# Attention on one core: the turned scores handed over head by head instead of in pairs

## The chip, the cores and the metric

The kernel runs on one core of a Trainium2 chip. The metric is the device time of one execution in microseconds; before the change the median of three runs is 1089.24 us (1088.88 to 1089.26).

## The reference, cut to what matters

The program is a stack of four blocks over 8 sequences of 256 tokens with 256 features: a state space mixer with a feed-forward part, a small mixture of low rank experts, causal attention, and a mixture of 64 experts. The change lies in the third, which is this (16 heads of 16 features):

```python
q = split_heads(x @ Wq + bq)
k = split_heads(x @ Wk + bk)
v = split_heads(x @ Wv + bv)
scores = jnp.einsum('bhqd,bhkd->bhqk', q, k) / jnp.sqrt(jnp.float32(dk))
scores = jnp.where(causal[None, None], scores, -jnp.inf)
attn = jax.nn.softmax(scores, axis=-1)
out = jnp.einsum('bhqk,bhkd->bhqd', attn, v)
return out.transpose(0, 2, 1, 3).reshape(b, n, d) @ Wo + bo
```

## The kernel before, in words

The 2048 tokens are worked through in 4 rounds of 512 tokens (two sequences), r = 0 to 3, with the last block's experts in a tail behind them. Each engine has its own hand written program, and semaphores are the only order between engines. Within a round the attention has 16 pairs of heads (two sequences of 16 heads).

Scores are computed twice. The first scores, `("S", n)`, queries by keys, serve only for the maximum of each row: TensorE (`scores`, L1376) multiplies them on top of a mask (L1388), VectorE takes the maxima (`maxima`, L2369, two reductions at L2376), and once in four pairs TensorE turns the maxima (`turn_maxima`, L1421, at L1426) and VectorE writes them into the queries (`keep_maxima`, L2380, at L2386), so that the second scores come out with the maximum already taken off. The second scores, `("ST", k)`, are the turned ones, keys by queries. ScalarE takes their exponential out of PSUM into `prT[k % 6]` (L1720), GpSimd sets to zero what lies above the diagonal of each head (`keep_causal`, L1816, at L1824), and TensorE multiplies the result with the values (`add_o`, L1429, at L1443 and L1446). `outputs` on VectorE (L2390) turns and scales what comes out, and `project_o` (L1451) multiplies with Wo.

A step of the loop at L1465 is one call `scores(n, n - LAG)` with LAG = 5: the first scores of pair n and the second scores of pair k = n - 5, so steps 0 to 4 have first scores alone, 5 to 15 both, 16 to 20 second ones alone. Each head is a product of 32 rows of the array. A pair n sits in two of the four strips of 32 rows, by the parity of n, and pair n - 5, of the other parity, in the other two. Each head has two products in each kind of scores: L1402 (128 columns) and L1405 (256 columns) for the first, L1413 (256 columns) and L1416 (128 columns) for the second. They are f32, and each shows as two matmuls in the trace. Around them in a step stand, in this order: `add_o` for pairs far behind (dictionary `add_at`), the masks, the products, and, after some steps, `turn_maxima` (steps 4, 8, 12, 16), a projection of queries or keys (steps 4 to 7, L1348), `project_o(0)` (step 17) or transposes for the next round (steps 18 and 19, L971).

PSUM has 8 banks. A plan made ahead gives every use of a bank a number, and each bank has two semaphores, one counted up when it is full and one when it is drained. The first scores use two neighbouring banks at a time, 6 and 7 or 2 and 3 in turn (4 and 5 for pairs 0 and 2). The second scores use banks 4 and 5 for each pair up to 13 and for 15, and banks 2 and 3 for pairs 12 and 14: one pair of banks, which TensorE can fill again only when ScalarE has read it. A pair of banks is counted as one use, on its even bank:

```python
pe.wait_ge(*plan.drained(("NM", k // 4), r))
pe.wait_ge(*plan.before(("ST", k), r))
```

stand ahead of all products of the step, one activation of 128x768 drains both banks, and GpSimd waits for that before the first of its two selects.

ScalarE's loop (L1716) also carries three copies of queries or keys (after k = 0, 1, 2) and the copies of the next round's transposed input (after k = 13, 14, at L1533). GpSimd's program in this part is: selects for k = 0 to 13, one power (`rs`, L1752, for the norm of the first two tiles), selects for 14 and 15, three more powers. VectorE's loop is at L2409: `outputs`, `keep_maxima`, `maxima`, in this order within a step.

Of the kernel before, what the change touches and what calls it, by code (L numbers as in the profile page):

```python
# [6 lines left out]
ACT = mybir.ActivationFunctionType  # L7
# [103 lines left out]
def sandwich(nc, A, out):  # L111
    with ExitStack() as ctx:
# [186 lines left out]
        for r in range(ROUNDS):  # L299
# [66 lines left out]
            for k in range(APAIRS):  # L366
                plan.use(("ST", k), 2 if k > 11 and k % 2 == 0 else 4, r)
# [663 lines left out]
        def _(pe):  # L1031
# [103 lines left out]
            for r in range(ROUNDS):  # L1135
# [240 lines left out]
                def scores(n, k):  # L1376
# [14 lines left out]
                    if k is not None:  # L1391
                        bt, ct, et, heads_t = of_pair(k)
                        ot = bt * SEQ
                        ST = pair_banks(("ST", k))
                        pe.wait_ge(*plan.drained(("NM", k // 4), r))
                        pe.wait_ge(*plan.before(("ST", k), r))
                    for half_of_keys in range(2):
                        if n is not None:
                            for i, (h, rows) in enumerate(heads):
                                qh, kh = qT[e][rows, c, o:o + SEQ], kT[e][rows, c, o:o + SEQ]  # L1400
                                if half_of_keys == 0:
                                    pe.matmul(S[:, i, 0:P], qh[:, 0:P], kh[:, 0:P], start=False, stop=False,  # L1402
                                              skip_group_check=True)
                                else:
                                    mm = pe.matmul(S[:, i, P:TRI], qh[:, P:SEQ], kh[:, 0:SEQ], start=False,  # L1405
                                                   stop=True, skip_group_check=True)
                            if half_of_keys == 1:
                                mm.then_inc(plan.fills(("S", n)), 1)
                        if k is not None:
                            for i, (h, rows) in enumerate(heads_t):  # L1410
                                qh, kh = qT[et][rows, ct, ot:ot + SEQ], kT[et][rows, ct, ot:ot + SEQ]
                                if half_of_keys == 0:
                                    pe.matmul(diagonals_apart(ST[:, i, :]), kh[:, 0:P], qh[:, 0:SEQ], start=True,  # L1413
                                              stop=False, skip_group_check=True)
                                else:
# [1130 lines left out]
```

## Time and profile before

| | before |
|---|---|
| median of 3 runs | 1089.24 us |
| the profiled execution | 1088.81 us |
| its span, first to last instruction | 1087.1 us |
| TensorE busy | 1003.4 us (92%) |
| VectorE busy | 783.4 us (72%) |
| ScalarE busy | 548.1 us (50%) |
| GpSimd busy | 393.3 us (36%) |

The span is what the traces show; the 1.7 us between span and execution lie around it. The busy shares are means over very different stages. The attention part of a round lasts some 45 us of about 245, four times over, and only the chain of waits and the timeline of that part say what ends last there. Matmuls are pipelined and their ends are modelled, so for TensorE the starts are what to read.

### The profile page before, as it was taken

How to read it: one execution, taken by the hardware profiler on the slowest of the kernel's cores; microseconds unless marked ns; L12 is line 12 of the kernel's file. 1: busy time of each engine (PE TensorE's matmuls, PEld its weight loads, DVE VectorE, ACT ScalarE, POOL GpSimd, SP SyncE). 2: the span in 40 equal slices, each digit the busy share in tenths (PEclk: the TensorE clock that was granted, in tenths of full speed). 3: DMA queues.
4: the chain of work that ended last, by engine and by line, in shares of the span. 5: the costliest groups of instructions: out<-in, count | busy, mean ns of one | idle time of the engine just before them, and what ended most of it. 6: DMA issues, size and time to landing. Idle time of an engine off the chain costs nothing.

```text
span 1087.1 us, 22200 instructions
## 1 busy us (share of the span) xinstructions
PE 1003.4 (92%) x8288; PEld 612.8 (56%) x8288; DVE 783.4 (72%) x1763; ACT 548.1 (50%) x1178; POOL 393.3 (36%) x605
## 2 busy tenths in 40 slices
PE   6999899889999999989999999989999999899776
PEld 3455546654545666654555666655455666657542
DVE  4889725778889755778889756779888636677425
ACT  3888620346888321446888321446888311531302
POOL 3476301132676011132666011132766101131752
PEclk9999999999999999999999999999999999999978
DMA  6899500003445000003444000004445804005667
GB/s 222 291 293 316 157 1 20 1 2 101 146 140 143 2 1 20 20 2 111 137 147 136 1 1 20 20 2 126 132 137 168 180 1 117 20 2 155 190 216 290
DMA packets 74746, 113.84 MB, mean 105 GB/s; under 512 B 6167, under 2 KB 64542, under 8 KB 73744
## 3 DMA queue, kind: packets, MB, share of 16 engines
q1 hardware_dynamic: 71952, 104.63, 31.6%
q0 software_dynamic: 1536, 3.60, 1.1%
q10 hardware_dynamic: 1152, 4.19, 1.0%
q8 instruction: 66, 1.08, 0.4%
q14 instruction: 40, 0.33, 0.1%
HBM read 93.60 MB, written 19.40 MB: 104 GB/s over the span
## 4 chain that ended last, share of the span: by engine, by line
PE 64%; DVE 14%; ACT 8%; issue 7%; POOL 4%; DMA 2%; SPq 1%; DVEq 0%; POOLq 0%; ACTq 0%
PE bank L991 25%; PE bank L1088 5%; PE bank L1181 4%; PE bank L1300 3%; DVE hf L1926 3%; PE bank L1198 2%; PE bank L1103 2%; PE bank L1004 2%; DMA x<-cum_dram 2%; PE bank L1348 2%; PE bank L1402 2%; PE bank L1405 1%; DVE nmax L2376 1%; POOL rs L1752 1%; PE bank L1360 1%
## 5 line engine op out<-in xcount | busy, mean ns | idle before, releaser
L991 PE MATMUL bank<-uT,w_in 128*128 128x512 f32 (+1 forms) x584 | 272.9, 607 | 3.9 <-DVE hf L1940 3.3
L1926 DVE SCALAR_TENSOR_TENSOR hf<-bank,conv_w,hf 128x510 f32<-128x510 f32 (+2 forms) x224 | 162.5, 744 | 34.4 <-ACT nmax L1599 20.1
L991 PEld LDWEIGHTS bank<-uT,w_in 128*128 128x128 f32 (+1 forms) x584 | 102.7, 188 | 124.0 <-issue 92.4
L1752 POOL TENSOR_TENSOR rs<-ve,half 128x2 f32<-128x2 f32 x56 | 38.9, 695 | 273.4 <-DVE ve L2079 273.2
L1582 ACT ACTIVATE hf<-bank,conv_b,conv_w 128x512 f32<-128x512 f32 x128 | 99.2, 775 | 51.3 <-PE bank L991 50.9
L991 PE MATMUL bank<-uT,w_gu 128*128 128x512 f32 x224 | 98.5, 594 | 0.0
L1181 PEld LDWEIGHTS bank<-hf 64*64 64x64 f32 x2048 | 74.1, 133 | 36.9 <-issue 31.5
L1181 PE MATMUL bank<-hf 64*64 64x128 f32 (+3 forms) x2048 | 88.2, 304 | 7.3 <-POOL hf L1815 3.2
L1560 ACT ACTIVATE xc<-bank 128x512 f32<-128x512 f32 x44 | 26.3, 597 | 104.1 <-PE bank L991 77.0
L2376 DVE TENSOR_REDUCE nmax<-bank 128x2 f32<-128x256 f32 (+1 forms) x128 | 65.0, 553 | 17.7 <-PE bank L1405 15.8
L991 PEld LDWEIGHTS bank<-uT,w_gu 128*128 128x128 f32 x224 | 42.5, 191 | 47.7 <-issue 47.2
L1815 POOL TENSOR_TENSOR hf<-hf,yg 128x506 f32<-128x506 f32 x52 | 65.8, 1266 | 2.4 <-issue 2.4
L1798 POOL TENSOR_TENSOR x<-x,late_keys 128x256 f32<-128x256 f32 x64 | 46.5, 748 | 48.3 <-DMA x<-cum_dram 48.3
L2195 DVE TENSOR_TENSOR turned_p<-dec,bank 128x768 f32<-128x768 f32 x64 | 58.6, 947 | 4.4 <-ACT dec L1639 3.6
L1940 DVE SCALAR_TENSOR_TENSOR hf<-bank,conv_w,hf 128x508 f32<-128x508 f32 x80 | 59.7, 747 | 2.8
L1088 PE MATMUL bank<-uT_moe,w_sgu 128*128 128x256 f32 x256 | 57.7, 380 | 0.0
L1300 PE MATMUL bank<-w_dn,hf 128*128 128x256 f32 x256 | 55.9, 379 | 0.0
L1541 ACT ACTIVATE uT<-bank 128x256 f32<-128x256 f32 x24 | 7.9, 381 | 92.4 <-PE bank L982 92.4
L1088 PEld LDWEIGHTS bank<-uT_moe,w_sgu 128*128 128x128 f32 x256 | 48.6, 191 | 10.2 <-issue 4.3
L1300 PEld LDWEIGHTS bank<-w_dn,hf 128*128 128x128 f32 x256 | 48.8, 190 | 8.2 <-issue 1.9
L2222 DVE TENSOR_TENSOR hf<-xc,bank 128x512 f32<-128x512 f32 x32 | 22.0, 687 | 39.9 <-PE bank L991 35.3
L1824 POOL TENSOR_SCALAR_AFFINE_SELECT turned_p<-turned_p 128x256 f32<-128x256 f32 x48 | 19.5, 429 | 82.0 <-ACT turned_p L1720 82.0
(356 smaller groups left out, 2161.1 us busy)
## 6 DMA issues: line engine op xcount, KB each, us to landing
hf<-cum_dram SPq DMA_DIRECT2D x32, 384.0 KB, 3.5
dec<-cum_dram SPq DMA_DIRECT2D x32, 384.0 KB, 3.9
tmp<-cum_dram SPq DMA_DIRECT2D x32, 384.0 KB, 3.6
x<-cum_dram SPq DMA_DIRECT2D x32, 384.0 KB, 4.0
y_dram<-xf SPq DMA_DIRECT2D x16, 512.0 KB, 6.2
w_in<-in_w_in SPq DMA_DIRECT2D x1, 3584.0 KB, 11.5
w_in<-in_w_egu SPq DMA_DIRECT2D x6, 512.0 KB, 10.6
w_in<-y_dram ACTq DMA_DIRECT2D x5, 512.0 KB, 9.4
```

The costliest lines, as they stand in the source:

```text
L991: mm = pe.matmul(plan[key][0:n, :], w[:, k, cols], uT[:, k, :], start=k == 0, stop=k == DC - 1)
L1088: mm = pe.matmul(plan.of(key, d)[:, i * HALF:(i + 1) * HALF], w_sgu[:, k, o + i * P:o + (i + 1) * P], uT_moe[:, k, j * HALF:(j + 1) * HALF ...
L1181: return pe.matmul(cb[keys, e, first:(SEQ, TRI)[j // 2]], B[:, o + j * KEYS:o + (j + 1) * KEYS], C[:, o + j * KEYS:o + SEQ], start=True, s ...
L1300: mm = pe.matmul(plan[("F", j)][:, i * D:(i + 1) * D], hf[:, f, t * P:(t + 1) * P], w_dn[:, f, :], start=f == 0, stop=f == FF // P - 1)
L1582: act.activation(dst, plan[key][:, :], ACT.Identity, bias=conv_b[:, j:j + 1], scale=conv_w[:, j, TAPS - 1:TAPS]).then_inc(tap0.sem, 1)
L1752: pool.tensor_tensor(rs[:, cols], ve[:, cols], half[:, cols], ALU.pow).then_inc(rstd_ready.sem, 1)
L1798: pool.tensor_tensor(diagonal, diagonal, late_keys[:, :].unsqueeze(1).broadcast_to([P, 2, P]), ALU.add).then_inc(masked.sem, 1)
L1815: pool.tensor_tensor(x, x, last_product, ALU.add).then_inc(conv_sum.sem, 1)
L1926: ins = dve.scalar_tensor_tensor(d, x, conv_w[:, j, TAPS - 1 - s:TAPS - s], d, ALU.mult, ALU.add)
L1940: dve.scalar_tensor_tensor(d, x, conv_w[:, j, TAPS - 1 - s:TAPS - s], d, ALU.mult, ALU.add)\
L2195: dve.tensor_tensor(sc[g % 4], dec[:, d:d + 2, :], both_cb[g % 2][:, :, 0:TRI], ALU.mult).then_inc(plan.drains(("CB", p, b)), 1)
L2376: ins = dve.tensor_reduce(nmax[:, n // 4 % 2, i, col:col + 33:32], S[:, :, cols], AX.X, ALU.max, negate=True)
```

## The change

The second scores become two uses in place of one: `("ST", k, 0)` on the even bank and `("ST", k, 1)` on the odd one, each with its own full and drained counts. The bank numbers stay. TensorE waits for each bank just ahead of the first product into it, and the order of the products within a step is new: today all heads' first halves and then all second halves, after the change first-scores head 0, turned head 0 first product, first-scores head 1, turned head 0 second product, and then the same with the second halves of the first scores and with turned head 1. ScalarE has two activations of 128x384 in place of one of 128x768, each with a wait of its own, and GpSimd waits for each head ahead of its select. The wait for the maxima (`NM`) still stands ahead of the whole step. Every sum and every exponential is the same.

```diff
             for k in range(APAIRS):
-                plan.use(("ST", k), 2 if k > 11 and k % 2 == 0 else 4, r)
+                for x in range(2):
+                    plan.use(("ST", k, x), (2 if k > 11 and k % 2 == 0 else 4) + x, r)
...
-                        ST = pair_banks(("ST", k))
                         pe.wait_ge(*plan.drained(("NM", k // 4), r))
-                        pe.wait_ge(*plan.before(("ST", k), r))
-                    for half_of_keys in range(2):
...
+                    def part_of_scores(i, part):
+                        h, rows = heads[i]
+                        qh, kh = qT[e][rows, c, o:o + SEQ], kT[e][rows, c, o:o + SEQ]
+                        if part == 0:
+                            return pe.matmul(S[:, i, 0:P], qh[:, 0:P], kh[:, 0:P], start=False, stop=False,
+                                             skip_group_check=True)
+                        return pe.matmul(S[:, i, P:TRI], qh[:, P:SEQ], kh[:, 0:SEQ], start=False, stop=True,
+                                         skip_group_check=True)
+
+                    def part_of_turned(x, part):
+                        h, rows = heads_t[x]
+                        ST = plan.of(("ST", k, x), r)
+                        qh, kh = qT[et][rows, ct, ot:ot + SEQ], kT[et][rows, ct, ot:ot + SEQ]
+                        if part == 0:
+                            pe.wait_ge(*plan.before(("ST", k, x), r))
+                            pe.matmul(diagonals_apart(ST), kh[:, 0:P], qh[:, 0:SEQ], start=True, stop=False,
+                                      skip_group_check=True)
+                        else:
+                            pe.matmul(ST[:, P:SEQ], kh[:, P:SEQ], qh[:, P:SEQ], start=False, stop=True,
+                                      skip_group_check=True).then_inc(plan.fills(("ST", k, x), r), 1)
+
+                    for part in range(2):
+                        for i in range(2):
+                            if n is not None:
+                                mm = part_of_scores(i, part)
+                            if k is not None:
+                                part_of_turned(part, i)
+                    if n is not None:
+                        mm.then_inc(plan.fills(("S", n)), 1)
...
                 for k in range(APAIRS):
-                    act.wait_ge(*plan.full(("ST", k), r))
                     if k >= 6:
                         act.wait_ge(*plan.full(("OT", (k - 6) // 2), r))
-                    act.activation(prT[k % 6], pair_banks(("ST", k))[:, :, 0:TRI], ACT.Exp)\
-                        .then_inc(plan.drains(("ST", k)), 1)
+                    for x in range(2):
+                        act.wait_ge(*plan.full(("ST", k, x), r))
+                        act.activation(prT[k % 6][:, x, :], plan.of(("ST", k, x), r)[:, 0:TRI], ACT.Exp)\
+                            .then_inc(plan.drains(("ST", k, x), r), 1)
...
                     for k in ks:
-                        pool.wait_ge(*plan.drained(("ST", k), r))
-                        settle(pool)
                         for i in range(2):
+                            pool.wait_ge(*plan.drained(("ST", k, i), r))
+                            settle(pool)
                             x = prT[k % 6][:, i, 0:SEQ].rearrange("p (b n) -> p b n", n=P)
                             pool.affine_select(x, x, pattern=[[0, 2], [1, P]], base=0, channel_multiplier=-1,
                                                compare_op=ALU.is_ge, fill=0.0).then_inc(causal.sem, 1)
```

## Rows read from the trace of the kernel before

**Rows 1.** The page, its first part: busy us, share of the span, instructions.
```profile
PE 1003.4 (92%) x8288; PEld 612.8 (56%) x8288; DVE 783.4 (72%) x1763; ACT 548.1 (50%) x1178; POOL 393.3 (36%) x605
```

**Rows 2.** Chain that ended last, round 1, steps 13 to 17: start, us, what.
```profile
472.36 0.82 ACT dec L1720
473.18 0.14 issue
473.31 0.38 PE bank L1402 x2
...
474.33 0.82 ACT dec L1720
...
476.25 1.02 DVE nmax L2376 x2
...
478.67 0.81 DVE hf L2386 x2
...
479.52 0.70 PE bank L1413 x4
```

**Rows 3.** The same chain, steps 18 to 20 and the end of the attention.
```profile
484.05 0.60 ACT turned_p L1720
...
484.76 0.84 ACT uT L1533 x2
...
488.05 0.82 ACT dec L1720
...
489.02 0.77 POOL dec L1824 x2
489.79 0.67 POOL rs L1752
...
490.55 0.75 DVE xf L2111 x2
...
491.34 0.66 PE bank L971 x4
```

**Rows 4.** Timeline, first products of steps 9 to 12: start, us, instruction, [idle before, releaser].
```profile
463.12 0.38 PE L1402 MATMUL bank<-sz,hf 32*128 32x128 f32 x2 [0.18 <-DVE hf L2386]
...
465.10 0.38 PE L1402 MATMUL bank<-yg,hf 32*128 32x128 f32 x2 [0.47 <-ACT dec L1720]
...
467.08 0.38 PE L1402 MATMUL bank<-yg,hf 32*128 32x128 f32 x2 [0.25 <-ACT hf L1720]
...
469.05 0.38 PE L1402 MATMUL bank<-sz,hf 32*128 32x128 f32 x2 [0.46 <-ACT turned_p L1720]
```

**Rows 5.** Timeline of TensorE, the products of step 13 and what follows them.
```profile
471.33 0.38 PE L1402 MATMUL bank<-sz,hf 32*128 32x128 f32 x2 [0.18 <-DVE hf L2386]
471.34 0.48 PE L1413 MATMUL bank<-hf,sz 32*128 32x256 f32 x2
...
471.88 0.38 PE L1416 MATMUL bank<-hf,sz 32*128 32x128 f32 x3
...
472.19 0.30 PE L1446 MATMUL bank<-dec,v_pad 128*32 128x128 f32 x2
```

**Rows 6.** Timeline, steps 2 and 3, two steps with first scores alone.
```profile
450.20 0.35 PE L1402 MATMUL bank<-yg,hf 32*128 32x128 f32 x2
...
450.21 0.29 PE L1388 MATMUL bank<-mask_keys,mask_rows 32*128 32x64 bf16 x8
...
450.34 0.36 PE L1402 MATMUL bank<-yg,hf 32*128 32x128 f32 x4
...
450.50 0.38 PE L1405 MATMUL bank<-yg,hf 32*128 32x256 f32 x2
```

**Rows 7.** Groups by line and shape on ScalarE: xcount | busy, mean ns | idle before.
```profile
L1560 ACT ACTIVATE xc<-bank 128x512 f32<-128x512 f32 x44 | 26.3, 597 | 104.1 <-PE bank L991 77.0 <-PE bank L1088 25.6 <-PE bank L1004 1.4
L1720 ACT ACTIVATE dec<-bank 128x768 f32<-128x768 f32 x32 | 25.9, 810 | 25.7 <-PE bank L1416 25.6
...
L1541 ACT ACTIVATE uT<-bank 128x256 f32<-128x256 f32 x24 | 7.9, 381 | 92.4 <-PE bank L982 92.4
```

More of the change, by code:

```diff
@@ L1393, in scores @@
                         ot = bt * SEQ
-                        ST = pair_banks(("ST", k))
                         pe.wait_ge(*plan.drained(("NM", k // 4), r))
-                        pe.wait_ge(*plan.before(("ST", k), r))
-                    for half_of_keys in range(2):
[L1398 to L1415, printed above, removed]
-                                    mm = pe.matmul(ST[:, i, P:SEQ], kh[:, P:SEQ], qh[:, P:SEQ], start=False,
-                                                   stop=True, skip_group_check=True)
-                            if half_of_keys == 1:
-                                mm.then_inc(plan.fills(("ST", k)), 1)
```

## The prediction

> **What bounds the kernel now.** I read the page first. TensorE is busy for 92% of the span and ScalarE for 50% [rows 1], so a change that lengthens ScalarE's work can pay only where TensorE stands still for it. The chain that ended last says where that is. In the middle of the attention (steps 9 to 16) a step is a loop between two engines: products, then the exponential (0.82 us), then 0.14 us until TensorE goes on, 1.97 us in all (472.36 to 474.33), of which 0.95 to 0.97 go by without a product [rows 2]. Every fourth step another engine ends last: VectorE, with maxima at 476.25, then outputs, then the maxima kept at 478.67, which lets step 17 start at 479.52 [rows 2]. Step 9 and step 13 start behind VectorE in the same way [rows 4, 5]. At the end of the attention the chain runs through ScalarE (exponential of pair 13, and behind it the copies for the next round), the exponential of pair 15, the two selects on GpSimd, a power, and the norm on VectorE, behind which TensorE goes on into the next round at 491.34 [rows 3]. From there the chain is products of TensorE for many us, so what is won by then stays won. The other three rounds show the same shape with the same step times.
>
> Two more readings matter. The four strips of the array work beside each other: in step 13 the first scores start at 471.33 and the turned ones at 471.34, the last products of both kinds follow from 471.88, and the next kind of product starts at 472.19, 0.86 us after the first [rows 5]. And TensorE has time to spare in a step: it stood idle for 0.47, 0.25 and 0.46 us before steps 10, 11 and 12 [rows 4]. These count from the modelled end of the masks; where nothing waits, the next product starts at 450.34 behind masks from 450.21 to 450.50 [rows 6], 0.16 us earlier, so the real spare is 0.63, 0.41 and 0.62.
>
> **The change part by part.** *Order of the products.* A turned head has 256 and then 128 columns in its own strip. Both heads already run side by side, so that head 0 is put ahead does not make it ready sooner: its two products lie behind each other in one strip anyway. It costs nothing either, if TensorE can pass over a product whose strip is taken: head 1's first product must start while seven matmuls ahead of it in the program still wait. The trace shows just that. The masks of step 3 start at 450.21 and its first product at 450.34, while step 2, which has started only its first two matmuls at 450.20, starts its L1405 at 450.50 [rows 6]; six matmuls are passed over, and a seventh by step 3's second head. So the products keep their 0.86 us. The Trainium skill states the opposite ("TensorE: Matmul & The Clock Gate", section "The mechanism" in "Packing small matmuls"): matmuls start and end strictly in program order. The trace disagrees, and what the rule would make of the time is the last rival below.
>
> *Exponentials.* From PSUM, 256 columns take 381 ns, 512 take 597, 768 take 810 [rows 7]: 0.84 ns a column, so 384 columns take 381 + 128 x 0.84 = 489 ns. Two in a row are less than the sum: two copies of 0.47 us each end within 0.84, and the copy behind the exponential starts after 0.60 of its 0.81 us plus an issue of 0.11, so 0.10 us of a start lies under the instruction ahead [rows 3]. The second one thus starts 0.39 (0.49 - 0.10) after the first if its bank is long full, 0.49 if nothing is hidden. I take 0.44 in the steady steps, where its bank gets full at just that time, and 0.39 in steps 16 to 20, where both fill together. Bounds of the pair: 0.88 to 0.98 us against 0.81 now.
>
> *The steady loop.* Call A the start of head 0's first product and D that of head 1's. The first exponential starts 1.03 after A (471.33 to 472.36 [rows 2, 5]), so head 0 can go on at A + 1.03 + 0.49 + 0.14 = A + 1.66 (now 1.98) and head 1 at A + 1.03 + 0.44 + 0.49 + 0.14 = A + 2.10. What is queued behind head 1's wait is the second half of the first scores and everything after it, so the 0.86 us count from D. Ahead of the next step TensorE then needs, from D, 1.98 - 0.63 = 1.35 us or 1.98 - 0.41 = 1.57 us in turn. From step 9 at 463.12 this gives A = 464.78 (D 465.22), then 465.22 + 1.57 = 466.79 (D 466.88), then 468.45 (D 468.89), against 465.10, 467.08 and 469.05 [rows 4]. Step 13 is VectorE's: its maxima of step 11 come 0.29 earlier, but the maxima are turned behind step 12's head 1, 0.16 earlier, so it starts about 0.2 earlier, 471.13. The same again gives 472.79, 474.80 and 476.46 (D 476.90, now 477.27). The maxima of step 15 are ready 0.48 earlier than 476.25, the turning in step 16 0.37, and step 17 starts at 479.14: **0.38 us won**. With 0.39 in place of 0.44 it is 0.60, with 0.49 it is 0.20.
>
> *Steps 5 to 8* are filled by the projections on TensorE. The new bank wait matters in step 8 alone: the exponentials of pair 2 would end at 459.87 + 0.88, and 0.14 later is 0.05 after the time that step's products start now. Loss 0.05 (0 to 0.15).
>
> *End of the attention.* Step 18 is 0.38 earlier, the copies behind pair 13 wait for a pair of exponentials that is 0.07 longer, so step 20 is 0.31 earlier. From the start of the last exponential to the end of the second select is 1.74 us now (488.05 to 489.79 [rows 3]). After the change the first select hides under the second exponential, and it is 0.88 + 0.16 + 0.39 = 1.43: 0.31 won. So the power at 489.79 and the products at 491.34 come 0.62 earlier. The power ahead of it, behind pair 13's selects, wins at least as much, so that VectorE's own chain does not hold this up.
>
> *Issue costs.* GpSimd has one more wait and one more count for each pair, ScalarE and TensorE one wait more. GpSimd is idle before these selects and TensorE can do without one joint wait ahead of the products; I put this at nothing, and at 0.03 us a step (about a fifth of the 0.14 hand-over) at worst, which is inside the bounds. The Trainium skill ("TensorE: Matmul & The Clock Gate", section "The cost: per-tile semaphore tail") gives some 26 ns for one more count. By it alone the sum would lose 0.026 x 8 x 4 = 0.8 us. No row here isolates it.
>
> *Sum.* 0.62 - 0.05 = 0.57 us a round, four rounds: 2.3 us. The profiled execution of 1088.8 us would be 1086.5, its span 1084.8. It lies 0.4 us under the median, so the median goes from 1089.24 to **1086.9**. With the bounds: (0.20 + 0.31 - 0.07 - 0.15) x 4 = 1.2 us gives 1088.1, (0.60 + 0.31 - 0.07) x 4 = 3.4 gives 1085.9.
>
> **The rivals.** *VectorE keeps it all.* The last product of the first scores now stands behind head 1's wait. If D comes half a us after A, VectorE's maxima are no sooner ready than now, and steps 13 and 17 stay. Only the selects remain: (0.31 - 0.07 - 0.05) x 4 = 0.8 us, 1088.5. For it: VectorE and ScalarE end last by turns already [rows 2, 4]. Against: the second exponential would have to hide nothing and pay a little more.
>
> *Slower: the pair of exponentials is dearer than two pieces on one line.* The place is head 1's bank. With x for the pair's time, two steps take (1.03 + x + 0.14) + 1.57 = 2.74 + x, against 3.96, so the loop loses from x = 1.22 us on. At x = 1.3 it is 0.04 on 7 steps, 0.47 in step 8, 0.49 at the copies, 0.13 at the selects: 1.4 us a round, 1094.8. For it: no row has an activation of 384 columns behind a wait just satisfied. Against: the straight line through three sizes [rows 7].
>
> *Slower: products wait for their own strip in program order.* If head 1 could start only when head 0's first product is through (0.54 us, from L1413 at 471.34 to L1416 at 471.88 [rows 5]), each step with turned scores is 0.54 longer on TensorE: steps 5 to 8 cost 1.9 us after 0.25 that already waits, the steady steps 0.4 in all since spare and longer block cancel, steps 18 and 20 1.1, less the 0.3 of the selects: 3.1 a round, 1101.6. Against: rows 6, by which a step passes over as many. This is the skill's rule in its mildest form.
>
> **How the numbers follow.** A measurement of this kernel can tell about 0.2% from no change, 2.2 us, so faster means under 1087.06 and slower over 1091.4. Forecast 0.62, with its own range 1085.4 to 1088.4, a little wider than the bounds for the issue costs; 0.38 of it under 1087.06. VectorE keeps it 0.20. Dearer exponentials 0.11. Own strip 0.07. That is faster 0.38 and, with a slightly larger gain of the kind not summed (first-scores head 0 no longer waits for any bank), 0.40; same 0.43; slower 0.17. The range 1085.4 to 1090.5 holds the first two and the mild part of the third.
>
> **What would show each step.** Right: exponentials of about 0.49 us, the second starting 0.39 to 0.49 after the first; the first product of turned head 1 about 0.4 us after that of head 0 in steps 10, 12, 14 and 16, and beside it in step 9 and 13; steady steps of 1.66 and 2.01 in turn; step 17 starting 0.2 to 0.6 earlier after step 9; the first select under the second exponential, and the last hand-over 1.43 in place of 1.74 us. Wrong: a block of products longer than 0.86 us from D, maxima of step 15 not earlier than now, or an exponential far over 0.5 us. The prediction falls if the next stage does not take up the earlier start at 491.34.

## The result and the profile after

| | before | after |
|---|---|---|
| median of the compared runs (6 and 6) | 1089.06 us (1088.48 to 1089.36) | 1083.56 us (1083.0 to 1085.51) |
| ratio, 95% interval | | 0.9953 (0.9942 to 0.9964) |
| the profiled execution, its span | 1088.81, 1087.1 us | 1083.0, 1081.3 us |

The change makes the kernel faster by 5.5 us. The forecast was 2.3 us and 1086.9, its range began at 1085.4: right in sign, too small by more than half.

The page of the kernel after; its busy line answers [rows 1], and the counts are the same on all engines but ScalarE, which has 64 more instructions and 3.1 us more of busy time.

```profile
span 1081.3 us, 22284 instructions
PE 1005.0 (93%) x8288; PEld 618.7 (57%) x8288; DVE 783.5 (72%) x1763; ACT 551.2 (51%) x1242; POOL 393.4 (36%) x605
```

To see where the time went I cut each round at three starts that every kernel of this study has: the turned product of step 9, that of step 20, and TensorE's first transpose of the normed tokens (L971 before, L972 after), all read from timelines. The third row of the table goes on from there to the first turned product of the next round, that of step 5, and in round 3 to the end of VectorE's last instruction, 2.2 us before the span's end.

| us, rounds 0 / 1 / 2 / 3 | before | after |
|---|---|---|
| step 9 to step 20 | 23.95 / 23.95 / 24.06 / 23.55 | 23.00 / 23.00 / 23.00 / 22.41 |
| step 20 to the normed tokens | 4.27 / 4.26 / 4.26 / 4.76 | 4.01 / 4.01 / 4.01 / 4.57 |
| from there to step 5 of the next round, or to the end | 206.18 / 206.27 / 206.00 / 107.52 | 206.24 / 206.49 / 206.00 / 106.60 |

The loop gives 0.95 + 0.95 + 1.06 + 1.14 = 4.1 us, the end of the attention 0.26 + 0.25 + 0.25 + 0.19 = 0.95 us. Between step 5 and step 9 of a round the kernel after takes 8.61 us instead of 8.56, which takes back 0.2 us. These 4.8 us are the change's. The other 1.0 us of the span's 5.8 lies in stages that the change doesn't touch: step 5 of round 0 comes 0.34 us sooner, the tail behind the last cut is 0.92 us shorter, and the stages between are 0.3 us longer. There the traces of all kernels scatter as much: step 5 of round 0 starts anywhere from 210.64 to 213.97 us, and the tail lasts 105.31 to 107.52 us. So I count that part as chance.

The stages of the table can be compared because the granted TensorE clock was 1.00 in them, its 2.4 GHz level, in all twelve traces but for one stretch, told at its kernel below. The 1.2 GHz level shows in the tail of every trace, for 18 to 27 us of it.

Which step won what is in the chain that ended last, round 1 of the kernel after (start, us, what). It answers [rows 2].

```profile
466.14 1.02 DVE nmax L2383 x2
...
468.56 0.77 DVE hf L2393 x2
469.33 0.04 issue
469.38 0.37 PE bank L1401
...
472.24 0.57 PE bank L1449 x8
472.81 0.19 PE bank L1389 x6
...
473.84 1.02 DVE nmax L2383 x2
...
476.26 0.77 DVE hf L2393 x2
477.03 0.04 issue
477.08 0.71 PE bank L1412 x4
```

The exponentials are gone from this view between step 13 (469.38) and step 17 (477.08). It now runs through TensorE's own products and masks, and, into steps 13 and 17 as before, through VectorE. That does not mean that ScalarE no longer matters. TensorE is busy with first scores while a turned product waits for its bank, so the view goes back along TensorE, but the rows below show turned products that start right behind an exponential. VectorE's part has hardly become shorter: from the start of these maxima to the products it is 3.24 us now (473.84 to 477.08) and was 3.27 [rows 2]. It is fed sooner. Counted from step 9, whose products start at 461.74, the maxima of step 15 start after 12.10 us instead of 13.13, and step 17 after 15.33 instead of 16.39.

The hand-over from exponential to product, in the timeline of the same round (start, us, engine, line, operation, idle time before and what ended it); TensorE's first turned products of steps 9, 10 and 12, and the pairs of exponentials ahead of steps 10 and 12:

```profile
461.75 0.48 PE L1412 MATMUL bank<-hf,sz 32*128 32x256 f32 x1
...
462.70 0.87 ACT L1727 ACTIVATE dec<-bank 128x384 f32<-128x384 f32 x2 [1.44 <-PE bank L1415]
...
463.24 0.48 PE L1412 MATMUL bank<-hf,sz 32*128 32x256 f32 x1
...
466.12 0.87 ACT L1727 ACTIVATE turned_p<-bank 128x384 f32<-128x384 f32 x2 [1.06 <-PE bank L1415]
466.50 0.35 PE L1401 MATMUL bank<-sz,hf 32*128 32x128 f32 x1
466.67 0.48 PE L1412 MATMUL bank<-hf,yg 32*128 32x256 f32 x1
...
467.05 0.48 PE L1412 MATMUL bank<-hf,yg 32*128 32x256 f32 x1
```

The first exponential of 466.12 takes 0.49 us and is through at 466.61; the turned product of head 0 starts at 466.67. The hand-overs in steps 10, 12 and 14, for both heads, measure 0.05 to 0.06 us, where they were 0.14 to 0.16 before. In steps 11 and 15 head 0's bank has been free for 0.4 us when TensorE gets to it. (In step 16, which has turned scores alone, so that no first-scores product stands between the wait for the maxima and that for the bank, it is still 0.145.) Head 1's product is 0.38 behind, as its bank comes free one exponential later. The first-scores product at 466.50 no longer waits for a bank of the turned scores at all.

ScalarE's exponentials, one of three groups by tile (busy us, mean ns of one, idle before); the other two have a mean of 488 ns:

```profile
L1727 ACT ACTIVATE dec<-bank 128x384 f32<-128x384 f32 x64 | 28.0, 491 | 24.0 <-PE bank L1415 24.0
```

The end of the attention, same chain, which answers [rows 3]:

```profile
485.76 0.50 ACT dec L1727
...
486.41 0.27 POOL dec L1831
486.68 0.11 issue
486.80 0.41 POOL dec L1831
487.20 0.67 POOL rs L1759
...
487.96 0.75 DVE xf L2118 x2
488.71 0.04 issue
488.76 0.66 PE bank L972 x4
```

From the start of the last exponential to the end of the second select it is 1.44 us (485.76 to 487.20), forecast at 1.43.

### The profile page after: what moved, and what is told of

Read it like the earlier page. It is cut to its first block, busy times and chain, and to the rows that moved or that the text cites. A ratio compares the mean times of both kernels' runs of the same rounds, so it can differ in the third digit from the quotient of the medians.

```text
span 1081.3 us, 22284 instructions
## 1 busy us (share of the span) xinstructions
PE 1005.0 (93%) x8288; PEld 618.7 (57%) x8288; DVE 783.5 (72%) x1763; ACT 551.2 (51%) x1242; POOL 393.4 (36%) x605
## 4 chain that ended last, share of the span: by engine, by line
PE 65%; DVE 14%; issue 7%; ACT 6%; POOL 5%; DMA 3%; SPq 0%; DVEq 0%; POOLq 0%; ACTq 0%
PE bank L992 25%; PE bank L1089 5%; PE bank L1182 4%; DVE hf L1933 3%; PE bank L1301 3%; PE bank L1199 2%; PE bank L1412 2%; PE bank L1104 2%; PE bank L1005 2%; PE bank L1349 2%; DVE nmax L2383 1%; PE bank L1361 1%; PE bank L1463 1%; POOL rs L1759 1%; DVE hf L1947 1%
## 5 line engine op out<-in xcount | busy, mean ns | idle before, releaser
L1566 ACT ACTIVATE xc<-bank 128x512 f32<-128x512 f32 x44 | 26.3, 597 | 104.1 <-PE bank L992 77.0
```

## The experiments

Nine other kernels ran, and the kernel after once more. All figures of stages are of round 1; rounds 0 and 2 agree with it within 0.02 us, but for the 24.06 of before in round 2, above. Round 3, which prepares no next round, has times of its own. Ratios are against the kernel before, on the same chip.

| kernel | ratio (95%) | median us | step 9 to 17 | step 9 to 20 | step 20 to normed tokens |
|---|---|---|---|---|---|
| before | 1 | 1089.06 | 16.39 | 23.95 | 4.26 |
| after | 0.9953 (0.9942, 0.9964) | 1083.56 | 15.33 | 23.00 | 4.01 |
| order only | 0.9993 (0.9975, 1.0011) | 1089.91 | 16.58 | 24.17 | 4.28 |
| split, old order | 0.9949 (0.9933, 0.9966) | 1084.47 | 15.53 | 23.20 | 4.01 |
| split, first scores first | 0.9941 (0.9915, 0.9967) | 1084.75 | 15.51 | 23.18 | 4.01 |
| wait moved alone | 0.9960 (0.9943, 0.9977) | 1085.34 | 15.76 | 23.32 | 4.26 |
| two waits at both heads | 0.9965 (0.9948, 0.9982) | 1086.24 | 15.54 | 23.30 | 4.01 |
| two waits at head 1 | 0.9953 (0.9936, 0.9970) | 1084.86 | 15.45 | 23.19 | 4.01 |
| two waits, other order | 0.9958 (0.9939, 0.9977) | 1085.18 | 15.46 | 23.21 | 4.01 |
| late wait attached | 0.9918 (0.9897, 0.9939) | 1082.21 | 15.26 | 22.87 | 3.94 |
| selects behind both heads | 0.9954 (0.9940, 0.9968) | 1085.19 | 15.33 | 22.99 | 4.35 |

The ratios can't tell most of these kernels from each other: their intervals are 2 to 6 us wide. The stage times can, since they repeat from round to round to 0.02 us. So the verdicts below go by the stages, and the ratio says only that the total doesn't contradict them. The scatter of the executions goes with the granted clock: of the 70 executions of the kernel before that ran beside these, the 36 with a mean granted clock of 0.989 or more have a median of 1088.7 us, the 20 with 0.986 or less one of 1092.7 us.

### The order of the products alone

The kernel before, with both banks still one use and one wait, one activation and paired selects; its loop is

```diff
-                    for half_of_keys in range(2):
-                        (first scores of both heads, then turned scores of both heads)
+                    for half_of_keys in range(2):
+                        for i in range(2):
+                            (first-scores head i, its half half_of_keys)
+                            (turned head half_of_keys, its product i)
```

> The kernel before with the new order of the products alone: both banks waited for ahead of the step, handed over together, one exponential for the pair. Theory of the prediction (a product whose strip is taken is passed over): the block of products stays at 0.86 us, steps 9 to 17 take 16.4 us, ratio 1.000. Rival (products wait for their strip in program order): the block is 0.3 to 0.54 us longer, steps 5 to 8 are each as much longer, ratio 1.005 to 1.011.

Measured: 24.17 us against 23.95, ratio 0.9993 (0.9975 to 1.0011). The timeline of TensorE in step 13 (L1412 are the first scores and L1401 the turned ones in this kernel; the first three lines are the first products of first-scores head 0, turned head 0 and turned head 1):

```profile
472.74 0.37 PE L1412 MATMUL bank<-sz,hf 32*128 32x128 f32 x1 [0.18 <-DVE hf L2389]
472.75 0.48 PE L1401 MATMUL bank<-hf,sz 32*128 32x256 f32 x1
...
472.78 0.48 PE L1401 MATMUL bank<-hf,sz 32*128 32x256 f32 x1
...
473.62 0.30 PE L1449 MATMUL bank<-dec,v_pad 128*32 128x128 f32 x2
```

Both turned heads start within 0.03 us of each other, though head 1's first product stands behind head 0's second in the program, and the block is 0.88 us (0.86 before [rows 5]). The chain has its exponentials as before, and the hand-over is 0.15 us. So the order alone wins nothing; it costs 0.2 us a round, since the turned products end a little later behind the first ones (1.04 us from product to exponential against 1.01). The rival of the own strip in program order, which wanted 0.54 us more in every step, is out. The Trainium skill ("TensorE: Matmul & The Clock Gate", section "The mechanism") has matmuls start strictly in program order; this kernel's trace does not agree, as a product passes over those that wait for another strip. In round 3 of this trace the granted clock fell to 0.50 from 966.0 to 972.8 us, and step 9 to step 20 took 26.70 us there. TensorE had been busy for 2.2 of the 3 us before. Round 3 of the kernel before is 0.40 us shorter than its rounds 0 and 1, so 23.8 us would be expected here, and the stretch costs some 2.9 us, an estimate, of this trace's span of 1091.9 us.

### Split banks, old order of the products

```diff
-                    for part in range(2):
-                        for i in range(2):
-                            if n is not None:
-                                mm = part_of_scores(i, part)
-                            if k is not None:
-                                part_of_turned(part, i)
+                    for part in range(2):
+                        if n is not None:
+                            for i in range(2):
+                                mm = part_of_scores(i, part)
+                        if k is not None:
+                            for x in range(2):
+                                part_of_turned(x, part)
```

> The changed kernel with the old order of the products (all first halves, then all second halves), the two banks still waited for, read and selected one by one. Theory of the prediction (in one strip the second product lies behind the first anyway, and head 1's wait ends 0.39 us after head 0's, before the 0.54 us that head 0's first product takes): the order gives nothing, steps 9 to 17 take 15.34 us as in the changed kernel, ratio 0.995. Rival (the order is what makes head 0 ready early): head 0's second product is held by head 1's wait, its exponential starts 0.2 to 0.4 us later in steps 10, 12, 14 and 16, steps 9 to 17 take 15.8 us or more, ratio 0.997.

Measured: 23.20 us, 0.20 over the kernel after, and still 0.75 under the kernel before. ScalarE and TensorE in its timeline, steps 10 and 11:

```profile
462.95 0.87 ACT L1728 ACTIVATE dec<-bank 128x384 f32<-128x384 f32 x2 [1.39 <-PE bank L1415]
...
464.03 0.38 PE L1415 MATMUL bank<-hf,sz 32*128 32x128 f32 x2
...
464.68 0.87 ACT L1728 ACTIVATE hf<-bank 128x384 f32<-128x384 f32 x2 [0.86 <-PE bank L1415]
```

Head 0's second product (L1415) stands behind head 1's wait and three other products here. It does not start later for that: it follows head 0's first by 0.54 us (463.49 to 464.03), as in the kernel after (463.24 to 463.78). What comes late is ScalarE's start, 0.65 us behind it in place of 0.41. So in steps 10, 12 and 14 the first exponential of the pair starts 1.19 to 1.25 us after the product instead of 0.95 to 1.01. In the trace's events the count that lets ScalarE go on comes only after the products ahead in the program, head 1's first and the last of the first scores, are through. The order that gives nothing by itself is thus worth 0.2 us a round once the banks are split: some 0.8 us of the 5. The 15.53 us to step 17 lie between what was expected (15.34) and the rival's 15.8.

### All first scores ahead of all turned ones

The same loop as in the kernel after, cut in two: first the four products of the first scores, then head 0 and head 1 of the turned ones. VectorE gets its maxima without any wait of the turned scores ahead of them.

```diff
-                    for part in range(2):
-                        for i in range(2):
-                            (first-scores head i, its part), (turned head part, its product i)
+                    if n is not None:
+                        (first scores: parts 0 of both heads, parts 1 of both heads)
+                    if k is not None:
+                        (turned head 0: both products, turned head 1: both products)
```

> The changed kernel with all four products of the first scores ahead of both bank waits. Theory (in the steps whose end VectorE sets, steps 11 and 15, the first scores' products already start as soon as TensorE is free): nothing changes, step 9 to step 20 takes 23.0 us, ratio 0.995. Rival V (VectorE's maxima are held up by the first scores' last product, which stands behind head 1's wait): step 9 to step 20 takes 0.3 us less or better, 22.7, ratio 0.994.

Measured: 23.18 us, 0.18 over the kernel after. If head 1's wait held VectorE up, this kernel had to be faster. It is slower, so the rival that VectorE keeps the whole gain is out: it does end last at steps 13 and 17, but its input comes as much earlier as the steps do. The expectation that nothing changes missed too. In the timeline step 11 starts 1.55 us after head 1's product of step 10 in place of 1.49, and in steps 11, 13 and 15 it is 1.06 us from product to exponential in place of 1.01.

### One wait moved, nothing split

The kernel before, with the wait for the joint bank taken from the head of the step to just ahead of the first turned product.

```diff
-                        pe.wait_ge(*plan.before(("ST", k), r))
...
                                 if half_of_keys == 0:
+                                    if i == 0:
+                                        pe.wait_ge(*plan.before(("ST", k), r))
                                     pe.matmul(diagonals_apart(ST[:, i, :])
```

> The kernel before with one line moved: the wait for the pair of banks stands ahead of the first turned product, behind the first halves of the first scores, so that it is no longer joined with the wait for the maxima. One exponential for the pair, old order. Theory J: the hand-over falls from 0.14 to 0.05 us, steps 9 to 17 take 16.0 us in place of 16.40, 0.4 us a round, 1087.4, ratio 0.9985. Rival (the number of waits costs nothing): hand-over 0.14, 16.40, ratio 1.000.

Measured: 23.32 us, 0.63 under the kernel before; ratio 0.9960 (0.9943 to 0.9977). Two thirds of what the whole change wins in the loop come with one line moved, with one exponential of 0.81 us and both banks still one use. It is more than was expected (step 17 after 15.76 us, expected 16.0). Its chain in step 10:

```profile
462.65 0.82 ACT dec L1721
463.47 0.04 issue
463.51 0.48 PE bank L1414 x2
```

The issue is 0.04 where [rows 2] have 0.14, and from the exponential's end to the product it is 0.05 us, in steps 10 to 12, 14 and 15. From product to exponential it is 0.97 us in those steps in place of 1.01. Two things were moved with this line. The first scores start beside the exponential (462.97 in its timeline), and the bank's wait stands by itself ahead of its product. The next kernels look at the second alone.

### Two waits ahead of each turned head

The kernel after, with the wait for the maxima, long fulfilled, written a second time right ahead of each bank's wait. It does nothing but stand there.

```diff
                         if part == 0:
+                            pe.wait_ge(*plan.drained(("NM", k // 4), r))
                             pe.wait_ge(*plan.before(("ST", k, x), r))
```

> The changed kernel, but ahead of the first turned product of each head stands a second wait, on the maxima, which is already met. Theory J (a product that has one wait goes on 0.05 us after the exponential, one that has two goes on 0.14 us after it, as all did before the change): the hand-over from an exponential to the next product of its bank is 0.14 again, steps 9 to 17 of round 1 take 15.5 us (15.34 in the changed kernel, 16.40 before), and the time is 0.7 us over the changed kernel: 1084.3, ratio to before 0.996. Rival (the shorter hand-over comes from the smaller piece or from the single bank, not from the number of waits): hand-over 0.05, steps 9 to 17 15.34, ratio 0.9953.

Measured: 23.30 us, 0.30 over the kernel after; step 17 after 15.54 us against 15.33. From step 5 to step 9 it takes 8.79 us against 8.61. Its timeline, step 12:

```profile
467.55 0.87 ACT L1728 ACTIVATE turned_p<-bank 128x384 f32<-128x384 f32 x2 [1.06 <-PE bank L1416]
467.93 0.46 PE L1401 MATMUL bank<-sz,hf 32*128 32x128 f32 x2
468.18 0.45 PE L1413 MATMUL bank<-hf,yg 32*128 32x256 f32 x1
...
468.56 0.45 PE L1413 MATMUL bank<-hf,yg 32*128 32x256 f32 x1
```

The exponential is through at 468.04 and the product starts at 468.18: 0.14 us, while the first scores start in the shadow of the exponential as in the kernel after. So the 0.14 us of the kernel before is not the price of a hand-over. It is the price of a hand-over whose wait is one of two, in this order. In the trace's own events one of the two waits is an instruction of its own, 0.05 us on TensorE, and the other belongs to the product; the separate one is the wait written last.

### Two waits at head 1 alone

```diff
                         if part == 0:
+                            if x == 1:
+                                pe.wait_ge(*plan.drained(("NM", k // 4), r))
                             pe.wait_ge(*plan.before(("ST", k, x), r))
```

> As the run with two waits ahead of each turned head, but with the second wait at head 1 alone. Theory (head 1's bank closes the loop: everything that follows on TensorE is counted from its start): nearly all of the 0.20 us that the two waits cost between step 9 and step 17 is back, 15.5 us against 15.33 in the changed kernel and 15.54 with both. Rival (head 0's hand-over counts as much): 15.4.

Measured: 15.45 us to step 17, 23.19 to step 20. Of the 0.21 us that both heads' second waits cost up to step 17, 0.12 are head 1's, and 0.19 of 0.30 up to step 20. The 15.45 us lie halfway between the theory's 15.5 and the rival's 15.4, so this run does not decide which head's hand-over closes the loop.

### The two waits written the other way round

```diff
                         if part == 0:
                             pe.wait_ge(*plan.before(("ST", k, x), r))
+                            pe.wait_ge(*plan.drained(("NM", k // 4), r))
```

> The run with two waits ahead of each turned head, with the two waits written in the other order: first the bank's, then the one on the maxima that is already met. In the traces so far, of two waits ahead of one instruction one becomes an instruction of its own, and it was the bank's, the one that ends late. Theory J2 (what costs is that the late wait is the separate instruction): written this way the early one is separate, the hand-over is 0.05 us, and step 9 to 17 takes 15.33 us as in the changed kernel. Rival J1 (any second wait costs 0.09 us, in whichever order): 0.144 and 15.54 as in the run with two waits.

Measured: the same two waits, and in steps 10, 12 and 14 the hand-over is 0.05 us again (step 12: the first exponential of the pair is through at 469.31 + 0.49 = 469.80, head 0's product starts at 469.86):

```profile
469.31 0.87 ACT L1728 ACTIVATE turned_p<-bank 128x384 f32<-128x384 f32 x2 [1.06 <-PE bank L1416]
469.86 0.48 PE L1413 MATMUL bank<-hf,yg 32*128 32x256 f32 x1
...
470.24 0.48 PE L1413 MATMUL bank<-hf,yg 32*128 32x256 f32 x1
```

Steps 10, 11 and 12 start 1.47, 3.34 and 4.89 us after step 9, as in the kernel after (1.50, 3.37, 4.92). So J1, by which any second wait costs 0.09 us at a hand-over, is out. But the time to step 17 is 15.46 us and not the 15.33 that J2 gave: the loss is now in steps 13 and 17 (7.70 and 15.46 against 7.64 and 15.33), which start behind VectorE. In step 17 J2 holds: the wait for the maxima is the late one, it stands as an instruction of its own in the trace's events, and the product starts 0.15 us after VectorE's write in place of 0.06. Step 13 is another matter:

```profile
472.56 0.37 PE L1401 MATMUL bank<-sz,hf 32*128 32x128 f32 x1 [0.25 <-DVE hf L2394]
472.67 0.45 PE L1413 MATMUL bank<-hf,sz 32*128 32x256 f32 x1
```

There the late wait belongs to the first-scores product, as in the kernel after, and both waits of the turned product are already met. Still it starts 0.11 us behind the first-scores product, where it was 0.01 in the kernel after, and in the kernel with the waits the other way round it is 0.11 as well (470.80 and 470.91). So a wait that is an instruction of its own costs time on TensorE wherever TensorE has to get through it after it could have gone on. At a hand-over that is the case only when the late wait is the separate one; where nothing is waited for, it is the case in either order.

### The late wait attached everywhere

The kernel after, with the wait for the maxima only where a new group of maxima begins, and on ScalarE the bank's wait written ahead of the one for `OT`, so that the one that comes late belongs to the activation. The waits left out are for a count already waited for.

```diff
-                        pe.wait_ge(*plan.drained(("NM", k // 4), r))
+                        if k % 4 == 0:
+                            pe.wait_ge(*plan.drained(("NM", k // 4), r))
...
-                    if k >= 6:
-                        act.wait_ge(*plan.full(("OT", (k - 6) // 2), r))
                     for x in range(2):
                         act.wait_ge(*plan.full(("ST", k, x), r))
+                        if k >= 6 and x == 0:
+                            act.wait_ge(*plan.full(("OT", (k - 6) // 2), r))
```

> The changed kernel with two of its remaining joined waits put right: ScalarE's wait for the bank is written ahead of the one for the values' product (pairs 6 to 15), and TensorE waits for the maxima only at the first of four pairs. Theory J2: from head 0's first product to its exponential it takes 0.95 us in pairs 6 to 15 as it does in 4 and 5, in place of 1.01; step 9 to step 20 takes about 22.8 us in place of 23.00, and the time is 0.8 us under the changed kernel, ratio 0.9945. Rival (ScalarE's 0.06 us have another cause): 1.01 and 23.0 stay, ratio 0.995.

Measured: from product to exponential it is 0.95 us in every step but 19 (0.98). In the kernel after it is that only up to step 10, whose pairs have no `OT` wait, and 1.01 in the others but 16 (0.98) and 19 (1.03). The hand-over in step 16 is 0.05 us now, where it was 0.145. The loop is 22.87 us (0.13 less), the end 3.94 (0.07 less). Its timeline, steps 11 and 12:

```profile
465.29 0.48 PE L1413 MATMUL bank<-hf,yg 32*128 32x256 f32 x1
...
466.25 0.87 ACT L1728 ACTIVATE turned_p<-bank 128x384 f32<-128x384 f32 x2 [1.00 <-PE bank L1416]
466.79 0.48 PE L1413 MATMUL bank<-hf,yg 32*128 32x256 f32 x1
```

The median is 1082.21 us (1080.84 to 1082.77), the ratio 0.9918 (0.9897 to 0.9939): the fastest version of the study. The stages account for 0.6 us of its lead over the kernel after, in all four rounds together; the expectation was 0.8. Its span is 0.8 us shorter than that of the kernel after. What the ratio shows beyond that may lie in the runs of before beside it, which spread from 1086.63 to 1093.95 us around a median of 1088.68; the two medians alone would give 0.994. This kernel changes both engines' waits at once, so the share of each in the total is not parted.

### The selects behind both heads

```diff
                         for i in range(2):
                             pool.wait_ge(*plan.drained(("ST", k, i), r))
-                            settle(pool)
+                        settle(pool)
+                        for i in range(2):
```

> The changed kernel, but GpSimd waits for both heads ahead of its first select, as before the change. Theory (the first select under the second exponential is worth the 0.26 us by which step 20 to the products of the normed tokens became shorter, 4.27 to 4.01): that stretch goes back to 4.3 to 4.4 us in rounds 0 to 2, the stretch from step 9 to step 20 stays at 23.00, and the time is about 1 us over the changed kernel, ratio 0.996. Rival (that part comes from something else, VectorE's side for one): 4.01 stays, ratio 0.995.

Measured: the loop is unchanged (22.99), the end of the attention is 4.35 us, 0.34 more than after and 0.09 more than before. ScalarE and GpSimd at the end:

```profile
488.11 0.87 ACT L1727 ACTIVATE dec<-bank 128x384 f32<-128x384 f32 x2 [0.85 <-PE bank L1415]
489.14 0.76 POOL L1832 TENSOR_SCALAR_AFFINE_SELECT dec<-dec 128x256 f32<-128x256 f32 x2 [1.66 <-ACT dec L1727]
489.87 0.69 POOL L1759 TENSOR_TENSOR rs<-ve,half 128x2 f32<-128x2 f32 x1
```

Both selects begin behind the pair, 1.03 us after its start, where the first one of the kernel after begins after 0.65. The gain of the end is the selects' alone. The 0.09 is what the split costs there without them: the pair of exponentials takes 0.87 us against 0.81, and it starts 1.01 us after the product against 0.97.

### The kernel after once more

The same kernel with a fresh trace.

> The changed kernel once more, for one more trace. If the attention part is steady and the rest is chance: step 9 to step 20 again takes 23.00 us in rounds 0 to 2 and 4.01 us follow, while the start of the first attention part and the time behind the last one differ from the first trace by up to 1 us each. Rival (the last 1 us of the gain lies behind the attention part and belongs to the change): both are within 0.2 us of the first trace, 211.3 and 106.6.

Measured: 1084.48 us, span 1082.7, 1.4 us more than the first trace. The stages are the same to 0.01 us (23.00, 4.00; 22.40 and 4.57 in round 3). The whole difference lies in the start of round 0's attention (212.24 against 211.28), the stages between the rounds' attentions, and the tail (106.91 against 106.60). So a difference of 1 us between the spans of two traces says nothing about a change of this kind; only the stages do.

## Why the prediction fell short

- **What bounds the kernel**: right. The loop of products and exponential in steps 9 to 16, VectorE every fourth step, the selects at the end, and a gain at the end of the attention that stays won: the stages behind it are unchanged.
- **Order of the products**: right that products of other strips pass by and that it gives nothing alone (16.58 to step 17, no gain). Wrong that it "does not make it ready sooner": head 0's second product starts no sooner, but with the old order ScalarE can go on only 0.24 us later, and the new order puts that product ahead of head 1's. Worth 0.2 us a round. The sum happened to be worked out for the new order, so this error did not touch it.
- **Exponentials**: 489 ns by the line through three sizes, 491 and 488 measured. The second starts 0.387 after the first, also in the steady steps where I took 0.44. So its bank is full by then, and this is the value of the lower end.
- **From product to exponential**: I took 1.03 us from [rows 2, 5]. It is 0.95 for pairs 4 and 5 and 1.01 from pair 6 on. The steady steps of the kernel before have 1.01 as well, so from pair 6 on only the reading was off, taken as it was in a single step and from the first scores' start; the 0.95 shows where no second wait stands ahead of the exponential, as the kernel with the late wait attached confirmed.
- **The hand-over**: this is the step that failed in its mechanism. The prediction carried 0.14 us from the kernel before into "A + 1.03 + 0.49 + 0.14", and wrote under the issue costs that TensorE "can do without one joint wait ahead of the products; I put this at nothing". It is 0.053 us after the change in steps 10, 12 and 14. Doing without the joint wait is what makes it so: put back, with the bank's wait written last, it gives 0.144. Step 16, which has no first scores, keeps 0.145.
- **What TensorE needs in a step**: the forecast had 1.57 us from head 1's product to the next step, out of 0.41 us of spare time. It is 1.49 (463.62 to 465.11). TensorE in steps 10 and 11 of the kernel after:

```profile
464.47 0.64 PE L1449 MATMUL bank<-dec,v_pad 128*32 128x256 f32 x8
465.04 0.26 PE L1389 MATMUL bank<-mask_keys,mask_rows 32*128 32x64 bf16 x6
465.11 0.48 PE L1412 MATMUL bank<-hf,yg 32*128 32x256 f32 x1
465.14 0.19 PE L1389 MATMUL bank<-mask_keys,mask_rows 32*128 32x64 bf16 x2
```

  The next products are 0.85 us behind head 1's, as forecast, but the turned product at 465.11 starts ahead of the last two masks, at 465.14, which stand before it in the program. The spare read from steps 2 and 3 was 0.08 too small.
- **The loop in sum**: the first step is now 0.95 + 0.49 + 0.05 = 1.49 (measured 1.50, forecast 1.66). As an estimate, putting the measured terms into the prediction's own recurrence one after another, with 1.49 and 0.05 in every step as it has them, step 17 comes 16.00 us after step 9 by the forecast, 15.78 with the second exponential 0.39 behind the first, 15.65 with 0.95 and 1.01 from product to exponential, 15.43 with the hand-over of 0.05, and 15.27 with TensorE's need of 1.49. Measured is 15.33. With a hand-over of 0.145 it would be 15.51, and the kernel with two waits at both heads shows 15.54. So 1.06 us were won instead of 0.38, by four terms that all erred to the same side, 0.22 + 0.13 + 0.22 + 0.16. The split into four is the recurrence's; of the four only the hand-over and the product to exponential were changed by a run of their own. The upper bound of 0.60 had only the first of them varied.
- **Step 8**: forecast a loss of 0.05, measured 0.03 from step 8 to step 9 and 0.06 from step 5 to step 9. The size is right by luck. The forecast had TensorE wait in step 8 for pair 2's exponentials, but in the kernel after these are through at 459.21 and the product starts at 459.43, 0.2 us later, where a hand-over takes 0.05.
- **End of the attention**: the copies were to take back 0.07. From step 17 to step 20 it is 7.67 us against 7.56, so 0.11. The last hand-over is 1.44 us (forecast 1.43), and the stretch is 0.25 shorter where 0.31 was forecast: from product to exponential it is 1.01 us there where it was 0.97, and with the late wait attached it is 0.95 and the stretch 3.94.
- **Issue costs**: the Trainium skill ("TensorE: Matmul & The Clock Gate", section "The cost: per-tile semaphore tail") has some 26 ns for one more count, by which the estimate was a loss of 0.8 us. No run here shows it or rules it out: the hand-overs got shorter for the other reason, and no kernel changes the number of counts alone.
- **Rivals**: VectorE keeps it all is refuted by the kernel with all first scores first, the dearer exponentials by the 491 ns, the own strip by the order-only kernel. All three would have been slower than what was measured. No rival stood on the fast side, and that, with three terms left without bounds on that side, is why the range missed. It was not the chance of 1.0 us: the 4.8 us of the stages alone would have given 1084.4, still under 1085.4.

## What to carry to other kernels

Before an instruction on the critical loop let the wait that comes last stand alone, or write it so that it belongs to the instruction, and leave out waits for what has already been waited for. Here a second wait ahead of each turned head cost 0.30 us a round between step 9 and step 20, a quarter of the 1.2 us a round that the whole change wins. When a loop's period is forecast as a sum of terms, give every term that was read from one row a bound of its own, on the fast side too. And an order of work that changes nothing today may decide tomorrow who is held up behind a wait: judge it together with the waits.

## What the runs showed of the hardware

- A hand-over from ScalarE to TensorE takes 0.05 us when the bank's wait is alone or attached, and 0.14 to 0.16 when the late wait is the separate one of two. On ScalarE the same costs 0.06 us (1.01 against 0.95). Two waits that are both met put a product 0.11 us behind the one ahead, in place of 0.01 with one.
- Two activations of 128x384 from PSUM behind each other take 0.87 us, not 0.98: 0.49 each, the second starting 0.387 after the first.
- TensorE starts a product that stands behind others in the program if its own strip of rows is free: in the kernel with the order alone head 1's first turned product at 472.78 with head 0's second still ahead of it, 0.03 us behind head 0's first. But the engine that waits for a product goes on only when the products ahead of it in the program are through too: with the old order in split banks the exponential started 0.65 us after head 0's second product, with the new one 0.41.
- 6.8 us at a granted clock of 0.50 in place of 1.00 cost this loop some 2.9 us, an estimate (26.70 us against an expected 23.8, order-only kernel, round 3).
- What stays open: step 5 of the first attention (210.64 to 213.97 us over twelve traces) and the tail (105.31 to 107.52) move from trace to trace by more than most single parts of this change are worth. No run here was made to find out why. It is not the clock in the first, where 1.00 was granted. In the tail the lower level lasts 17.8 us in the kernel after and 26.2 before, but also 26.3 with the late wait attached, whose tail is shorter than that of the kernel after.
